# Opening of an attention and expert kernel: first 512 rows loaded and normalised in two halves, casts and the second group's normalisation on ScalarE, and a score pair exchanged with a set of transposes

**Trace summary.** The page is one execution under the profiler, slowest core; times in us unless marked ns, Lnnn a source line. Parts: engine busy times, 40 slices in busy tenths (PEclk is TensorE's granted clock), DMA queues, the critical chain, the costliest instruction groups (busy, mean ns, idle before and its releaser), DMA issues.

```text
span 1084.7 us, 20164 instructions
## 1 busy us (share of the span) xinstructions
PE 1059.7 (98%) x7425; PEld 712.6 (66%) x7425; DVE 750.6 (69%) x1148; ACT 428.3 (39%) x520; POOL 86.0 (8%) x73
## 2 busy tenths in 40 slices
PE   7999999999999999999999999979999999999997
PEld 4666666666666666666666666667666666666665
DVE  6999588578578579569669669678654554553555
ACT  4655434443343443443343443365323222232221
POOL 1223001001001001002002002010000000000000
PEclk9999999999999999999999999998999999999999
DMA  9000000000000000000000000005000000000001
GB/s 320 1 0 0 1 1 0 0 0 0 0 0 0 0 0 0 0 0 0 0 0 0 0 1 1 0 1 194 2 1 20 19 0 19 19 0 19 19 1 40
DMA packets 14454, 18.39 MB, mean 17 GB/s; under 512 B 1312, under 2 KB 13920, under 8 KB 14048
## 3 DMA queue, kind: packets, MB, share of 16 engines
q1 hardware_dynamic: 13808, 18.06, 4.9%
q10 hardware_dynamic: 624, 0.04, 0.0%
HBM read 13.87 MB, written 4.23 MB: 17 GB/s over the span
## 4 chain that ended last, share of the span: by engine, by line
PE 89%; DVE 7%; issue 3%; DMA 0%; ACT 0%; POOL 0%; DVEq 0%
PE sc L411 27%; PE sc L540 15%; PE acc L423 9%; PE acc L425 9%; PE acc L427 9%; PE acc L554 5%; PE acc L557 5%; PE acc L556 5%; PE sc L398 2%; DVE htot L889 1%; DVE pl L836 1%; DVE ph L834 1%; DVE zbuf L826 1%; PE acc L452 1%; PE sc L384 1%
## 5 line engine op out<-in xcount | busy, mean ns | idle before, releaser
L423 PE MATMUL acc<-vmat,ph 128*128 (+1 forms) x1024 | 279.1, 273 | 3.2 <-DVE pl L836 3.2
L425 PE MATMUL acc<-vmat,ph 128*128 (+1 forms) x1024 | 280.0, 273 | 0.0
L427 PE MATMUL acc<-vmat,pl 128*128 (+1 forms) x1024 | 278.2, 272 | 0.0
L633 ACT ACTIVATE zbuf<-zbuf 128x1024 f32<-128x1024 f32 x128 | 135.3, 1057 | 344.0 <-DVE zbuf L826 343.9
L826 DVE TENSOR_TENSOR zbuf<-sc,lw 128x1024 f32<-128x1024 f32 x128 | 156.6, 1223 | 150.9 <-PE sc L411 150.1
L836 DVE TENSOR_TENSOR pl<-ebuf,ph 128x1024 f16<-128x1024 f32 x128 | 178.4, 1393 | 4.4
L721 ACT ACTIVATE ebuf<-sc,b1sel 128x512 f32<-128x512 f32 x128 | 81.0, 684 | 213.6 <-PE sc L540 213.6
L411 PE MATMUL sc<-xtTh,xnTh 128*128 (+1 forms) x512 | 152.2, 379 | 1.3 <-DVE xtTh L818 1.2
L411 PE MATMUL sc<-xtTl,xnTh 128*128 (+1 forms) x512 | 152.3, 379 | 0.0
L411 PE MATMUL sc<-xtTh,xnTl 128*128 (+1 forms) x512 | 152.3, 379 | 0.0
L1125 DVE CAST ph<-ebuf 128x1024 f16<-128x1024 f32 x64 | 44.4, 694 | 148.8 <-PE acc L557 148.7
(11 more groups left out here) (167 smaller groups left out, 1006.1 us busy)
## 6 DMA issues: line engine op xcount, KB each, us to landing
xres<-in_L_attn_x_dram SPq DMA_DIRECT2D x8, 512.0 KB, 6.7
lw<-in_L_ffn_w_dram SPq DMA_DIRECT2D x16, 256.0 KB, 5.8
out_dram<-xres SPq DMA_DIRECT2D x7, 512.0 KB, 2.9
lw<-lflat SPq DMA_DIRECT2D x1, 1792.0 KB, 12.9
lw<-lflat SPq DMA_DIRECT2D x1, 1232.0 KB, 10.0
xn_f<-in_L_ffn_b_dram SPq DMA_DIRECT2D x1, 1024.0 KB, 9.0
lw<-lflat SPq DMA_DIRECT2D x1, 1008.0 KB, 4.8
out_dram<-xres SPq DMA_DIRECT2D x2, 256.0 KB, 2.3
```

The lines of the kernel that those rows point to most:

```text
L423: pe.matmul(acc[:, t, 0:D + 1], ph[:, u, s * IB + t * P:s * IB + (t + 1) * P], vtile(jt, 0, D + 1), start=(start and s == 0), stop=False)
L425: pe.matmul(acc[:, t, 0:D], ph[:, u, s * IB + t * P:s * IB + (t + 1) * P], vtile(jt, VLO, D), start=False, stop=False)
L427: mm = pe.matmul(acc[:, t, 0:D + 1], pl[:, u, s * IB + t * P:s * IB + (t + 1) * P], vtile(jt, 0, D + 1), start=False, stop=(stop and s == 1))
L633: act.activation(zbuf[:, u], zbuf[:, u], ACT.Tanh).then_inc(tanh_ok, 1)
```

**Timings so far.**

| | us |
|---|---|
| median of 3 runs | 1088.29 |
| lowest and highest run | 1086.62, 1088.31 |
| span of the profiled execution | 1084.7 |
| PE busy in it | 1059.7 (98%) |
| DVE busy | 750.6 (69%) |
| ACT busy | 428.3 (39%) |
| POOL busy | 86.0 (8%) |

**Reference program.**

```python
def _L0_attn_ref(x, W, b):
    x_tran = jnp.matmul(x, W) + b
    weights = jnp.einsum('bsd,btd->bst', x_tran, x)
    lw = _loc_weights(steps)                 # 1/|i-j|, 0 on the diagonal
    weights = jnp.exp(jnp.tanh(weights * lw))
    weights = weights * off_diag
    weights = weights / (jnp.sum(weights, axis=-1, keepdims=True) + EPS)
    return jnp.matmul(weights, x)
...
x = L0_attn_x                                # 1 x 4096 x 256, fp32
x = x + _layernorm(_L0_attn_ref(_layernorm(x, axis=-1), L0_attn_W, L0_attn_b), axis=-1)
x = x + _layernorm(_L0_ffn_ref(_layernorm(x, axis=-1), ...), axis=-1)   # 2 of 8 experts
```

**Change tried.** The first 512 rows are loaded as two transfers of 256 rows, one on SyncE's queue and one on ScalarE's. Statistics, power, normalisation, cast and low part of group 0 are done for each half, and the casts go from VectorE to ScalarE. The transposes of group 0 are issued as their halves come. The low part of W is computed behind the low parts of group 0, and VectorE copies `xnTl` of group 0 out of PSUM. Group 1 is normalised on ScalarE, with a shift (minus mean times rstd) made on VectorE ahead of `xt_split(0)`. On PE, the second score pair of group 0 stands ahead of the transposes of group 1.

```diff
-            load_x(0, x_in[0])
+            sp.dma_start(xres[:, halves[0], :], xv[0][:, halves[0], :]).then_inc(x_first, 16)
...
-            for u in range(2):
-                power(u, u)
+            pool.wait_ge(var_first, 1)
+            pool.tensor_tensor(rstd[:, 0, halves[0]], vtmp[:, 0, halves[0]], half[:, halves[0]], ALU.pow).then_inc(rstd_first, 1)
+            pool.wait_ge(var_ok, 1)
+            pool.tensor_tensor(rstd[:, 0, halves[1]], vtmp[:, 0, halves[1]], half[:, halves[1]], ALU.pow).then_inc(rstd_ok, 1)
+            power(1, 1)
...
-            transposes(0)
+            for part, lo in enumerate((0, VLO)):
+                for i, ts in enumerate(halves):
+                    pe.wait_ge(((vh_first, vl_first), (vh_ok, vl_ok))[i][part], 1)
+                    for k in range(KD):
+                        for t in range(ts.start, ts.stop):
+                            mm = pe.transpose(tdst(0, part)[:, k * IB + t * P:k * IB + t * P + P],
+                                              vtile(t, lo + k * P, P), ident[:, :])
+                mm.then_inc(tp_ok, 1)
...
             scores(0, 0, 0, wait_z=False, first=True)
+            pe.wait_ge(xtf_ok, KD)
+            scores(0, 0, 1, wait_z=False)
             transposes(1)
-            scores(0, 0, 1, wait_z=False)
             block0_step(1, first=True)
...
         def _(act):
+            act.dma_start(xres[:, halves[1], :], x_d[0].rearrange("(g t p) d -> g p t d", t=TB, p=P)[0][:, halves[1], :]).then_inc(x_in[0], 16)
...
-            copy_xnT(0)
+            act.wait_ge(xn_first, 1)
+            act.activation(bass.AP(vmat, 0, [[NT * VW, P], [VW, TB // 2], [1, D]]), xn_f[:, 0, halves[0]], ACT.Copy).then_inc(vh_first, 1)
+            act.wait_ge(xn_ok, 1)
+            act.activation(bass.AP(vmat, VW * TB // 2, [[NT * VW, P], [VW, TB // 2], [1, D]]), xn_f[:, 0, halves[1]], ACT.Copy).then_inc(vh_ok, 1)
+            act.wait_ge(tp_ok, 1)
+            act.activation(xnTh[:, 0:BLK], tdst(0, 0), ACT.Copy).then_inc(tp_hi, 1)
             act.wait_ge(small_in, 48)
             xt_bias(0)
+            act.wait_ge(shift_ok, 1)
+            for t in range(TB):
+                ins = act.activation(xn_f[:, 1, t, :], xres[:, TB + t, :], ACT.Identity,
+                                     bias=shift[:, t:t + 1], scale=rstd[:, 1, t:t + 1])
+            ins.then_inc(xn_ok, 1)
             v_hi(1, 1)
...
-            ve.wait_ge(x_in[0], 16)
-            x_stats(0, 0)
+            for i, ts in enumerate(halves):
+                ve.wait_ge((x_first, x_in[0])[i], 16)
+                for t in range(ts.start, ts.stop):
+                    ve.bn_stats(stats[:, 0, t, :], xtile(0)(t)).then_inc(st_ok, 1)
+                ve.wait_ge(st_ok, ts.stop)
+                for t in range(ts.start, ts.stop):
+                    ve.bn_aggr(mv[:, 0, t, :], stats[:, 0, t, :]).then_inc(mv_ok, 1)
+                ve.wait_ge(mv_ok, ts.stop)
+                ve.tensor_scalar(vtmp[:, 0, ts], mv[:, 0, ts, 1], EPS_LN, None, ALU.add).then_inc((var_first, var_ok)[i], 1)
+            for i, ts in enumerate(halves):
+                ve.wait_ge((rstd_first, rstd_ok)[i], 1)
+                for t in range(ts.start, ts.stop):
+                    ins = ve.tensor_scalar(xn_f[:, 0, t, :], xtile(0)(t), mv[:, 0, t, 0:1],
+                                           rstd[:, 0, t:t + 1], ALU.subtract, ALU.mult)
+                ins.then_inc((xn_first, xn_ok)[i], 1)
+            for i, ts in enumerate(halves):
+                ve.wait_ge((vh_first, vh_ok)[i], 1)
+                ve.tensor_tensor(bass.AP(vmat, ts.start * VW + VLO, [[NT * VW, P], [VW, TB // 2], [1, D]]), xn_f[:, 0, ts],
+                                 bass.AP(vmat, ts.start * VW, [[NT * VW, P], [VW, TB // 2], [1, D]]),
+                                 ALU.subtract).then_inc((vl_first, vl_ok)[i], 1)
             ve.wait_ge(w_in, 16)
             ve.wait_ge(w_hi, 1)
             ve.scalar_tensor_tensor(out=Wl[:, :, :], in0=Wf[:, :, :], scalar=WSCALE, in1=Wh[:, :, :],
                                     op0=ALU.mult, op1=ALU.subtract).then_inc(w_lo, 1)
-            x_norm(0, 0)
-            ve.wait_ge(xn_ok, 1)
-            ve.tensor_copy(vblock(0, 0, D), xn_f[:, 0]).then_inc(vh_ok, 1)
-            ve.wait_ge(vh_ok, 1)
-            ve.tensor_tensor(vblock(0, VLO, D), xn_f[:, 0], vblock(0, 0, D), ALU.subtract).then_inc(vl_ok, 1)
+            ve.wait_ge(tp_ok, 2)
+            ve.tensor_copy(xnTl[:, 0:BLK], tdst(0, 1)).then_inc(tp_lo, 1)
             ve.wait_ge(x_in[1], 16)
             x_stats(1, 1)
+            ve.wait_ge(rstd_ok, 2)
+            ve.scalar_tensor_tensor(out=shift[:, :], in0=mv[:, 1, :, 0], scalar=-1.0, in1=rstd[:, 1, :],
+                                    op0=ALU.mult, op1=ALU.mult).then_inc(shift_ok, 1)
             xt_split(0)
-            x_norm(1, 1)
             ve.wait_ge(vh_ok, 2)
```

More of the change, by code:

```diff
@@ L115, in program @@
         rden = sb("rden", [P, TB])
+        shift = sb("shift", [P, TB])
         den = sb("den", [P, TB])
@@ L150, in program @@
         x_in = [sem(f"x_in{g}") for g in range(4)]
+        x_first = sem("x_first")
+        var_first = sem("var_first")
+        rstd_first = sem("rstd_first")
+        xn_first = sem("xn_first")
+        vh_first = sem("vh_first")
+        vl_first = sem("vl_first")
+        shift_ok = sem("shift_ok")
         xrest_in = sem("xrest_in")
```

**Forecast.** PE, dense from 29.3 us, was taken as the bound: 0.3 us gained at first scores, 0.3 lost by the exchange, some 0.2 of that a wait that disappears, sum 0.1. Predicted 1088.4 us, range 1087.0 to 1089.9.

**After the run.** The edit hardly moved the run time (-0.24%).

The changed kernel took 1084.65 us (median of 8 runs, 1084.4 to 1086.38), the kernel before on the same chip 1087.58 (8 runs, 1086.62 to 1088.31): a ratio of 0.9976, 95% interval 0.9967 to 0.9986. It is faster by 0.24%, 2.6 us by the ratio and 1.5 to 3.6 us by its interval. The medians lie 2.9 us apart, the two profiled spans 2.1 us (1084.7 and 1082.6).

What follows compares the result with a forecast made beforehand.

Steps and rivals of the forecast that it cites:

- From 29.3 us on PE has no gaps, so the start of the dense stretch counts one for one.: From 29.3 us PE is busy 30.60 of 30.70 us, so the change gains what it moves that stretch's start.
- Little of group 0's gain reaches the scores: first scores at 16.2.: In the opening, first scores start at 16.2 against 16.51, a gain of 0.3 us, behind group 1's power and the shift.
- The exchange makes group 1's scores start 0.3 us later than before, at 24.2.: Group 1's scores wait until both its transposes are copied: 24.2 against 23.93, a loss of 0.3 us.
- The likeliest time, taken from one set of runs.: Whole kernel: 1088.4 us, range 1087.0 to 1089.9, with chance 0.89 of staying within 0.2%.
- The way to be slower, a half clock during the first scores, 1093.5 us.: PE idles about 3.3 us before first scores; a lower clock for the following 5.2 us would give about 1093.5 us.

**Why the prediction was wrong.**

The prediction was no change, 1088.4 us. The kernel became 2.6 us faster by the ratio (1084.65 us). The main cause of the measured outcome is that everything on TensorE behind the opening starts 1.5 us earlier (the same matmul at 102.04 us before and at 100.54 after). It is the sum of three parts that the traces show: first scores 1.02 us earlier (15.49 instead of 16.51), 0.34 lost by the exchange up to the first product of probabilities with V (28.58 instead of 29.26 is a gain of 0.68), 0.80 won in the next 21 us. To that comes about 1 us that most executions of the kernel before lose and its first profiled one did not: one of its three profiles shows it, as a stretch at half clock; for the other executions it is inferred from their times.

**"From 29.3 us on PE has no gaps, so the start of the dense stretch counts one for one."** This step failed, and it cost the forecast 0.8 us. It rested on 30.60 us busy of 30.70. But the busy time of overlapping matmuls hides late starts: the transposes below are shown as busy for 219 ns each, and start as little as 56 ns apart. From the first product with V to the product behind the transposes of group 3 the kernel before needs 20.99 us and the changed one 20.18. The late starts lie behind TensorE's sequencer, the part that reads and issues its instructions: the trace shows register work on it (`FUSED_REGOPS` on PEldq) for the instructions of the loop over the groups of keys. In the kernel before (by line: number, durations least/median/most in ns, first and last start in us) it reached the scores of the loop's step 3 (group 3 of keys) with no lead over the array:

```profile
L411 PEldq FUSED_REGOPS  x4: 46/46/46, 46.3 to 46.9; - x4
L411 PE MATMUL sc<-xtTh,xnTh x4: 379/379/388, 46.4 to 47.9; 128*128 128x512 f16 x4
...
L384 PEldq FUSED_REGOPS  x16: 46/46/60, 47.9 to 49.9; - x16
L384 PE MATMUL sc<-ident,vmat x16: 219/219/228, 49.0 to 50.0; 128*128 128x128 f16 x16
```

In the changed kernel it was 1 us ahead:

```profile
L422 PEldq FUSED_REGOPS  x4: 46/46/46, 44.3 to 44.9; - x4
L422 PE MATMUL sc<-xtTh,xnTh x4: 378/379/379, 45.3 to 46.8; 128*128 128x512 f16 x4
...
L395 PEldq FUSED_REGOPS  x16: 46/46/60, 45.9 to 47.9; - x16
L395 PE MATMUL sc<-ident,vmat x16: 219/219/219, 47.9 to 48.7; 128*128 128x128 f16 x16
```

Read the first pair of each against the end of ScalarE's bias of the product with W, first before, then after:

```profile
45.00 1.25 ACT L627 ACTIVATE accs<-sc,bcol 128x512 f32<-128x512 f32 x2
```

```profile
42.97 1.25 ACT L647 ACTIVATE accs<-sc,bcol 128x512 f32<-128x512 f32 x2
```

In the kernel before the register work of these scores starts at 46.3, when the bias ends (45.00 + 1.25), and the matmuls follow at once at 46.4, 0.22 us late. In the changed kernel the bias ends at 44.2, and the matmuls start 1 us later, when the array is free. The second pair: with no lead the register work for the last transposes (to 49.9) is behind the array, and they are spread to 50.0, where the product behind them starts 0.4 us late; one instruction costs the sequencer about 0.12 us there (16 in 2.0 us) and the array 0.056. The last 0.2 us lies at the transposes of step 2 (1.17 us up to the product behind them, 0.97 in the changed kernel).

ScalarE's bias stands behind a cast that waits for VectorE's normalisation (42.51 before, 40.48 after), so it is VectorE's lead that arrives here. The lead is made by the exchange: with both score pairs of group 0 first, VectorE multiplies the second pair by the location weights at 20.88 instead of 24.13 and starts group 2's statistics at 22.02 instead of 25.27, and its first split of probabilities starts 3.25 us ahead of the first product with V (25.33 and 28.58), not 2.0 us (27.26 and 29.26). The lead was 2.0 us and the stretch 20.98 to 20.99 us in three profiles of the kernel before and in two of the changed kernel with the old TensorE order, and 2.0 and 20.98 to 21.20 us in the two kernels with a longer warm-up. It was 3.25 and 20.17 to 20.18 in the changed kernel, in the kernel before with the new order alone, and in the changed kernel with group 1's normalisation back on VectorE or with the first 512 rows in one transfer. That the order on TensorE closes the gaps is thus shown both ways; the lead changed together with the order in every kernel here, so that it carries the effect is read from the traces and no run changes it alone.

On judging how close a kernel is to its best possible time, the Trainium skill says in "Perfetto Trace Analysis", in the note at its head, that "matmul busy time (the `TensorMatrix` row) is a bad metric, because matmuls are pipelined". This trace agrees: 0.8 us of late starts lay in a stretch shown as 99.7% busy. The section "Sequencer Loop" of the same page of the Trainium skill says that a sequencer pushes engine instructions into a queue, and starts executing control instructions in its own microcode. I take the register work in the rows above to be of the second kind; in the trace its 16 pieces for the last transposes took 2.0 us in both kernels, and where there was no lead they set the pace.

**"Little of group 0's gain reaches the scores: first scores at 16.2."** Right in its reason, too small in its size: they started at 15.49, and 0.7 of the gain was missed. The product with W ended 2.0 us earlier, not 1.5. Group 1's statistics started at 10.67, not 11.1, which is 0.43 of the 0.7. The chain from there to the end of the power took 3.17 us, exactly as before, and from there to the split of the biased product it took 0.11 us, not 0.2. From the split to the scores it took 1.54 us, not 1.72: in the kernel before the second cast had to wait for the second biased half until 16.0, and in the changed kernel that half was ready at 13.96, before the first cast was done. The step took a distance from the old trace that held a wait of its own. That the shift ahead of the split holds the scores back is shown: with group 1 normalised on VectorE again the split started at 12.72 and the first scores at 14.44, and the kernel took 1083.56 us, ratio 0.9964. The two halves on two queues are worth 0.46 us of first scores: with one transfer they started at 15.95. With group 1 on VectorE the first scores came 2.07 us earlier than in the kernel before; about 1.6 of that is left for the work in halves, the casts on ScalarE and the later low part of W, which no run separates.

**"The exchange makes group 1's scores start 0.3 us later than before, at 24.2."** They started at 23.41, 0.52 us earlier than before, since the first scores came 0.7 earlier than forecast. The cost of the exchange itself was right: 8.0 us from the first scores to group 1's were forecast and 7.92 were measured, against 7.42 before, with a wait of 1.67 us for the second copy. Up to the first product with V the loss is 0.34 us, where the forecast had 0.4. That the exchange buys VectorE's lead was missed. In the kernel before, the exchange alone gave 1087.38 us, a ratio of 0.9999, so it is not what made the kernel faster by itself. With the old order put back the changed kernel took 1083.8 us, ratio 0.9968 against the kernel before; the interval (0.9958 to 0.9978) overlaps that of the changed kernel, so no gain from the exchange is shown in the time.

**The likeliest time, taken from one set of runs.** The forecast stood on 1088.29 us, the median of 3 runs, and on a profile of the kernel before in which the clock was full in the opening. Its median over 8 runs was 1087.58. A further profile, of an execution of 1087.29 us, had 3.4 us at half clock from 10.8 us on and its first product with V 0.83 us later. The typical execution of the kernel before lies about 1 us above its first profiled one; that of the changed kernel (1084.65) only 0.25 above its own (1084.4). The 1.5 us of the opening, 0.2 of the later half-clock stretch, 0.4 at the end and this difference of 0.7 make 2.8 of the 2.9 us between the medians. That the last 0.7 is the clock is in part argued: over 51 executions of the kernel before, 27 of the 38 longer ones had a granted clock of 0.993 or less on average, against 2 of the 13 shorter ones, and 11 of the longer ones had not. The changed kernel has one profile, with a full clock in the opening; that the clock falls less often there is inferred from its times, and the reason is not settled. With 96 first warm-up transposes instead of 64 the kernel before took 1086.6 us, ratio 0.9992 with an interval to 1.0002, and its profile had the stretch nevertheless.

**The way to be slower, a half clock during the first scores, 1093.5 us.** The profiled execution of the changed kernel had none. TensorE idled 2.26 us before them, not 3.3; the forecast's own terms give 2.4 (the product with W ends at 15.26 before and 1.5 earlier after, the scores start at 16.2). The event is real, and it struck both profiles of the changed kernel with the old TensorE order (from 16.1 and 15.3 us). Its price was over-estimated: a stretch of 3.4 us cost 0.83 and 1.44 us of the first product with V in the kernel before, without and with the longer first warm-up, and 1.40 us of the first scores in the kernel with the exchange alone, not 5.

**What to carry to other kernels.**

A stretch in which TensorE is shown busy all the time can still hold late starts; compare the starts of the same matmul in both traces before a change ahead of it is counted one for one. An exchange that makes TensorE wait once can win some of it back by the lead that the other engines get (here 0.34 us lost and 0.80 won in the traces, and no difference clear of the noise in the times), and such a lead is read as the distance between VectorE's and TensorE's first step of the loop. Before a fraction of a per cent is forecast from one profile, look whether that execution was a typical one: here its span was that of the quickest of eight.

**What the runs showed of the hardware.**

TensorE's granted clock fell to half, 1.2 GHz, for 3.4 us within the first 20 us in five of the eleven profiles, at 10.8, 12.3, 12.5, 15.3 and 16.1 us, in four kernels. TensorE had idled for 1.2 to 2.8 us in one piece that ended between 0 and 2.1 us ahead of each fall, but profiles with idle pieces of 1.2 to 2.6 us kept a full clock, two of the kernel before among them. The warm-up transposes in front started 107 ns apart at first and 56 ns apart from 5.1 to 7.9 us on, at another time in each profile: 5.1 to 7.4 us in those with a fall, 6.2 to 7.9 us in those without. Two executions of one kernel differed by such a stretch: 1086.57 us without and 1087.29 us with it. Register work for a 128x128 transpose of the loop took TensorE's sequencer about 0.12 us, and the transpose itself the array 0.056 us at full clock.
